# One step of delay for the second half of a layernorm: splitting `p2_pre2ln` in the attention stage of a fused gated-attention and MLP kernel

## The chip, the cores and the metric

The kernel runs on the 8 cores of one Trainium2 chip. Each core computes one of the 8 sequences of the batch (4096 tokens of width 1024), with all weights for itself, and no core waits for another. The metric is the device time of the slowest core, in microseconds; lower is better.

## What is computed

The reference is a gated attention layer, a residual and a layernorm, then a two-layer MLP, a residual and a layernorm (cut to what matters):

```python
normed = layernorm(x) * norm_g + norm_b
v, gate = split(silu(normed @ W_h + b_h))          # 2048 wide each
qk = silu(normed @ W_qk + b_qk)                    # 128 wide, then four scaled heads
sim = quad_q @ quad_k.T / 256 + rel_pos_bias       # in groups of 256 tokens
quad_out = square(relu(sim)) @ v
lin_out = lin_q @ (lin_k.T @ v / n)
attn = (gate * (quad_out + lin_out)) @ W_o + b_o + x
x2 = layernorm(x + attn)
out = layernorm(x2 + relu(x2 @ W1 + b1) @ W2 + b2)
```

## The kernel before

The kernel is written engine by engine: each engine has one function with its instructions in program order, and the engines meet by counting semaphores. `wge(engine, "c_name", n)` lets an engine wait until the counter has reached n. Nothing reorders this by itself, so the order of the calls in each function is the schedule.

There are three stages. The first computes v, the gate and the query and key heads, and spills them to HBM. The second, which the change touches, runs over NT = 32 tiles of 128 tokens (step `tau`; two tiles are one attention group g). The third is the MLP, over 8 groups of 4 tiles.

In the second stage each step does these things.

- **TensorE** (`emit_tensor`, loop `for tau in range(NT)`): `_emit_x2T(tau - 3)` transposes the normalized tile x2bf of three steps back (8 small matmuls, line 828); `p2_quad(tau)` makes the attention output of this tile (12 matmuls, lines 723 and 727); in even steps `p2_sim` makes the scores of the next group (line 706); `p2_gatedT(tau - 1)` transposes the gated tile (16 small matmuls in four banks of four, line 741; the third bank waits until ScalarE has copied out the first); `p2_Wo(tau - 1)` is the projection, two passes of 1 + 16 matmuls (lines 757 and 762).
- **VectorE** (`emit_vector`): in even steps `p2_simb` (scores plus bias, line 1236), in odd steps `p2_attnT` (square, line 1243); `p2_gated(tau)` (gate times attention output, four operations, line 1255); `p2_pre2ln(tau - 1)`. That last one adds the residual to both passes of Wo of tile tau - 1 (lines 1266 and 1272), sums the row (line 1276), waits for ScalarE's sum of squares, runs the six small operations of `smalls_a` (lines 1160 to 1171), waits for ScalarE's square root (`c_s2a`), and then does one small operation (`smalls_b`, line 1176) and writes x2bf (line 1283).
- **ScalarE** (`emit_scalar`): `_emit_xfmev(tau - 3)` copies the transposed x2bf out (line 1076) and sends it off; `p2_sqrt(tau - 2)` (line 1006); in even steps `p2_relu` (line 979, needs `p2_simb`); `p2_gfmev(tau - 1)` copies the transposed gated tile out in four casts (line 991); two loads of the gate; `p2_x2f(tau - 2)` writes the normalized tile in float32 (line 1013) and sends it off; `p2_ln2sq(tau - 1)` squares and sums (line 999).

Two waits tie the stage together. The transpose of x2bf waits for the tile it reads:

```python
    def _emit_x2T(tn, tau):
        wge(tn, "c_x2bf", tau + 1)
        wge(tn, "c_gtev", min(4 * (tau + 1) + 4, 4 * NT))
        wge(tn, "c_p2h", min(tau + 2, NT))
```

and the residual add waits for the projection of its own tile:

```python
            wge(ve, "c_x2f", u - 1)
            wge(ve, "c_womm", 2 * u + 1)
```

Of the kernel before, what the change touches and what calls it, by code (L numbers as in the profile page):

```python
# [61 lines left out]
def build_program(NT=32, dbg=False, phases=3):  # L62
# [221 lines left out]
    def wge(eng, nm, v):  # L284
        if v > 0:
            eng.wait_ge(S[nm], v)
# [546 lines left out]
    def emit_scalar(sc):  # L833
# [89 lines left out]
        for t in range(NT):  # L923
# [12 lines left out]
            u = t + L  # L936
# [27 lines left out]
        def load_gate_half(k):  # L964
            u, h = divmod(k, 2)
            kp = k - 3
            if kp >= 0:
                tp, hp = divmod(kp, 2)
                wge(sc, "c_gated", 4 * tp + 2 * (hp + 1))
            D["g2"].issue(sc, T["g2"][:, (k % 3) * DM:(k % 3 + 1) * DM],  # L970
                          g_sp[u * 128:(u + 1) * 128, h * DM:(h + 1) * DM])
# [3 lines left out]
        def p2_relu(gg):  # L975
            if not (0 <= gg < NG):
                return
            wge(sc, "c_simb", gg + 1)
            sc.activation(T["sims"][:, (gg % 2) * 512:(gg % 2 + 1) * 512],
                          T["sims"][:, (gg % 2) * 512:(gg % 2 + 1) * 512],  # L980
                          AF.Relu).then_inc(S["c_relu"], 1)

        def p2_gfmev(u):
            if not (0 <= u < NT):
                return
            for b in range(4):
                wge(sc, "c_gtmm", 4 * u + b + 1)
                if b == 0:
                    wge(sc, "c_womm", 2 * u - 2)
                bank = 1024 if b % 2 == 0 else 512  # L990
                sc.copy(T["gfm"][:, (u % 2) * HID + b * 512:(u % 2) * HID + (b + 1) * 512],  # L991
                        E0[:, bank:bank + 512]).then_inc(S["c_gtev"], 1)

        def p2_ln2sq(u):
            if not (0 <= u < NT):
                return
            wge(sc, "c_pre2", u + 1)
            wge(sc, "c_sqst", NT + u)
            sc.activation(T["sq2"][:], T["pre2"][:, (u % 2) * DM:(u % 2 + 1) * DM],  # L999
                          AF.Square, accum_out=T["sumsq"][:, u:u + 1]).then_inc(S["c_sqst"], 1)  # L1000

        def p2_sqrt(u):
            if not (0 <= u < NT):
                return
            wge(sc, "c_v2a", u + 1)
            sc.activation(T["s_all"][:, u:u + 1], T["rcp"][:, u:u + 1], AF.Sqrt).then_inc(S["c_s2a"], 1)

        def p2_x2f(u):
            if not (0 <= u < NT):
                return  # L1010
            wge(sc, "c_v2b", u + 1)
            D["x2o"].wait(sc, u - 2)
            sc.activation(T["x2f"][:, (u % 2) * DM:(u % 2 + 1) * DM],
                          T["pre2"][:, (u % 2) * DM:(u % 2 + 1) * DM],
                          AF.Identity, bias=T["nms"][:, u:u + 1],
                          scale=T["s_all"][:, u:u + 1]).then_inc(S["c_x2f"], 1)
            wge(sc, "c_x2f", u + 1)
            D["x2o"].issue(sc, x2_sp[u * 128:(u + 1) * 128, :],
                           T["x2f"][:, (u % 2) * DM:(u % 2 + 1) * DM])

        p2_relu(0)
        for tau in range(NT):
            g = tau // 2
            _emit_xfmev(sc, tau - 3)
            p2_sqrt(tau - 2)
            if tau % 2 == 0:
                p2_relu(g + 1)
            p2_gfmev(tau - 1)
            for k in (2 * tau + 3, 2 * tau + 4):
                if k < 2 * NT:  # L1030
                    load_gate_half(k)
            p2_x2f(tau - 2)
            p2_ln2sq(tau - 1)
        _emit_xfmev(sc, NT - 3)
        p2_sqrt(NT - 2)
        p2_gfmev(NT - 1)
        p2_ln2sq(NT - 1)
        p2_sqrt(NT - 1)
        p2_x2f(NT - 2)
# [29 lines left out]
    def _emit_xfmev(sc, tau):  # L1069
        if tau < 0:  # L1070
            return
        D["xfmo"].wait(sc, tau - 2)
        for b in range(2):
            wge(sc, "c_x2T", 2 * tau + b + 1)
            bank = 1536 if b == 0 else 512
            sc.copy(T["xfmt"][:, (tau % 2) * DM + b * 512:(tau % 2) * DM + (b + 1) * 512],
                    E0[:, bank:bank + 512]).then_inc(S["c_xfmev"], 1)
        wge(sc, "c_xfmev", 2 * tau + 2)
        D["xfmo"].issue(sc, xfm_sp[tau, :, :],
                        T["xfmt"][:, (tau % 2) * DM:(tau % 2 + 1) * DM])  # L1080
# [3 lines left out]
    def emit_vector(ve):  # L1084
# [3 lines left out]
        def vch(inst):  # L1088
            inst.then_inc(S["vq"], 1)
            vqn[0] += 1  # L1090
            return inst

        def vsync():
            if vqn[0] > 0:
                ve.wait_ge(S["vq"], vqn[0])
# [61 lines left out]
        def smalls_a(lo, n):  # L1157
            cols = (slice(None), slice(lo, lo + n))
            vsync()
            vch(ve.tensor_scalar(T["mu"][cols], T["sums"][cols], 1.0 / DM, None, ALU.mult))  # L1160
            vsync()
            vch(ve.tensor_scalar(T["nmu"][cols], T["mu"][cols], -1.0, None, ALU.mult))
            vsync()
            vch(ve.tensor_tensor(T["veps"][cols], T["mu"][cols], T["mu"][cols], ALU.mult))
            vsync()
            vch(ve.scalar_tensor_tensor(T["veps"][cols], T["sumsq"][cols], 1.0 / DM,
                                        T["veps"][cols], ALU.mult, ALU.subtract))
            vsync()
            vch(ve.tensor_scalar(T["veps"][cols], T["veps"][cols], EPS, None, ALU.add))
            vsync()  # L1170
            return ve.reciprocal(T["rcp"][cols], T["veps"][cols])

        def smalls_b(lo, n):
            cols = (slice(None), slice(lo, lo + n))
            vsync()
            return ve.tensor_tensor(T["nms"][cols], T["nmu"][cols], T["s_all"][cols], ALU.mult)
# [12 lines left out]
        for t in range(NT):  # L1189
            u = t + L  # L1190
# [40 lines left out]
        def p2_simb(gg):  # L1231
            if not (0 <= gg < NG):
                return
            wge(ve, "c_sim", gg + 1)
            wge(ve, "c_relu", gg - 1)
            ve.tensor_tensor(T["sims"][:, (gg % 2) * 512:(gg % 2 + 1) * 512],
                             E0[:, 0:512], T["biasT"][:], ALU.add).then_inc(S["c_simb"], 1)
# [18 lines left out]
                                 E1[:, b * 512:(b + 1) * 512],  # L1256
                                 T["g2"][:, gsl:gsl + 512], ALU.mult).then_inc(S["c_gated"], 1)

        def p2_pre2ln(u):
            if not (0 <= u < NT):  # L1260
                return
            D["x2"].wait(ve, u)
            wge(ve, "c_x2bf", u - 1)
            wge(ve, "c_x2f", u - 1)
            wge(ve, "c_womm", 2 * u + 1)
            ve.scalar_tensor_tensor(T["pre2"][:, (u % 2) * DM:(u % 2) * DM + 512],
                                    T["x2t"][:, (u % 2) * DM:(u % 2) * DM + 512],
                                    2.0, E0[:, 1536:2048], ALU.mult, ALU.add).then_inc(S["c_p2h"], 1)
            wge(ve, "c_womm", 2 * u + 2)
            wge(ve, "c_p2h", u + 1)  # L1270
            vsync()
            ve.scalar_tensor_tensor(T["pre2"][:, (u % 2) * DM + 512:(u % 2) * DM + 1024],  # L1272
                                    T["x2t"][:, (u % 2) * DM + 512:(u % 2) * DM + 1024],
                                    2.0, E0[:, 0:512], ALU.mult, ALU.add).then_inc(S["c_pre2"], 1)
            wge(ve, "c_pre2", u + 1)
            vch(ve.reduce_sum(T["sums"][:, u:u + 1], T["pre2"][:, (u % 2) * DM:(u % 2 + 1) * DM], axis=AX))  # L1276
            wge(ve, "c_sqst", NT + u + 1)
            smalls_a(u, 1).then_inc(S["c_v2a"], 1)
            wge(ve, "c_s2a", u + 1)
            smalls_b(u, 1).then_inc(S["c_v2b"], 1)  # L1280
            vsync()
            wge(ve, "c_x2T", 2 * u - 2)
            ve.tensor_scalar(T["x2bf"][:, (u % 2) * DM:(u % 2 + 1) * DM],
                             T["pre2"][:, (u % 2) * DM:(u % 2 + 1) * DM],
                             T["nmu"][:, u:u + 1], T["s_all"][:, u:u + 1],
                             ALU.add, ALU.mult).then_inc(S["c_x2bf"], 1)
# [3 lines left out]
        for tau in range(NT):  # L1290
            g = tau // 2
            if tau % 2 == 0:
                p2_simb(g + 1)
            else:
                p2_attnT(g + 1)
            p2_gated(tau)
            p2_pre2ln(tau - 1)
        p2_pre2ln(NT - 1)

        if phases < 3:  # L1300
            return
# [81 lines left out]
```

## Time and profile before

| | us |
|---|---|
| median of 2 runs | 2436.83 |
| fastest and slowest of them | 2425.04 to 2448.61 |
| the profiled execution | 2423.54 |
| span of its slowest core (core 1) | 2422.0 |
| spans of all 8 cores | 2404.9 to 2422.0 |
| TensorE busy | 2018.8 |
| ScalarE busy | 769.8 |
| VectorE busy | 529.1 |

The profile is of one execution, on its slowest core. The busy time of a matmul is modelled and overlaps with its neighbours, so the time of a stretch is better read from when its instructions start. The granted clock of TensorE is a share of 2.4 GHz: 1.00 is the upper level and 0.50 the lower one, 1.2 GHz. The second stage reaches from about 860 to 1400 us of the span.

### The profile page before, as it was taken

The numbers are of one execution on the slowest core, as the hardware profiler recorded it, in microseconds if no ns is written. First come the engines' busy times: TensorE is split into PE (matmuls) and PEld (weight loads), VectorE is DVE, ScalarE is ACT, GpSimd is POOL, SyncE is SP. The second block draws the span as 40 slices with busy tenths as digits, with TensorE's granted clock in tenths as the row PEclk, the third lists the DMA queues.
The fourth block names the chain that finished last, engine by engine and source line by source line (L and its number), as shares of the span: only waits on it lengthen the run. The fifth ranks groups of instructions, "written<-read, shape, count | busy, mean of one in ns | idle before, by whom it ended". The sixth has DMA issues, their size and how long they took to land.

```text
span 2422.0 us, 28168 instructions; the slowest of 8 cores (2404.9 to 2422.0 us)
## 1 busy us (share of the span) xinstructions
PE 2018.8 (83%) x9498; PEld 862.5 (36%) x9498; DVE 529.1 (22%) x1118; ACT 769.8 (32%) x1256; POOL 96.8 (4%) x178
## 2 busy tenths in 40 slices
PE   0258999999999928888888869999999999998988
PEld 0013333333333313333333424344333434343433
DVE  0211212222221114444444401101010101020202
ACT  1344444444433303333333322222222222222231
POOL 1000111111111100000000000000000000000000
PEclk9968999999999968899999989999999999999999
DMA  9812443544434495666666362011111111120201
GB/s 164 135 46 83 133 124 119 137 133 128 135 101 109 112 283 161 189 187 196 189 198 195 106 187 62 38 44 44 44 44 44 44 44 44 35 70 1 70 1 52
DMA packets 125203, 256.27 MB, mean 106 GB/s; under 512 B 57629, under 2 KB 66150, under 8 KB 123016
## 3 DMA queue, kind: packets, MB, share of 16 engines
q1 hardware_dynamic: 80792, 129.40, 17.1%
q10 hardware_dynamic: 27648, 92.29, 11.2%
q0 software_dynamic: 16624, 32.79, 8.8%
q8 instruction: 80, 1.31, 0.2%
q14 instruction: 59, 0.48, 0.1%
HBM read 188.64 MB, written 112.20 MB: 124 GB/s over the span
## 4 chain that ended last, share of the span: by engine, by line
PE 76%; ACT 7%; DVE 6%; DMA 5%; issue 5%; SPq 1%; DVEq 1%; ACTq 0%
PE E L639 20%; PE E L811 19%; PE E L794 17%; PE E L762 10%; PE E L636 4%; ACT h L1051 2%; DMA xt<-x 2%; ACT wh L906 2%; DVE sums L1276 2%; PE E L658 1%; PE E L741 1%; PE E L757 1%; ACT vt L888 1%; DVE pre L1272 1%; DMA w<-w1bf_sp 1%
## 5 line engine op out<-in xcount | busy, mean ns | idle before, releaser
L794 PE MATMUL E<-xfm,w 128*128 128x512 bf16 x2048 | 461.9, 384 | 74.5 <-ACT h L1051 60.4
L639 PE MATMUL E<-wh,nfm 128*128 128x512 bf16 x2048 | 505.8, 391 | 0.0
L811 PE MATMUL E<-w,h 128*128 128x512 bf16 x2048 | 453.2, 379 | 0.0
L794 PEld LDWEIGHTS E<-xfm,w 128*128 128x128 bf16 x2048 | 198.6, 99 | 336.4 <-issue 113.5
L811 PEld LDWEIGHTS E<-w,h 128*128 128x128 bf16 x2048 | 195.2, 98 | 241.1 <-issue 14.6
L1051 ACT ACTIVATE h<-E,b_fm 128x512 bf16<-128x512 f32 x256 | 173.7, 687 | 319.9 <-PE E L794 319.9
L639 PEld LDWEIGHTS E<-wh,nfm 128*128 128x128 bf16 x2048 | 183.1, 99 | 253.6 <-issue 80.7
L762 PE MATMUL E<-wo,gfm 128*128 128x512 bf16 x1024 | 256.0, 408 | 0.0
L1309 DVE TENSOR_TENSOR pre<-E,x2r 128x1024 f32<-128x1024 f32 x32 | 39.2, 1224 | 866.3 <-PE E L811 866.3
L636 PE MATMUL E<-bh_eff_bf,ones 1*128 1x512 bf16 x256 | 100.3, 392 | 89.4 <-ACT vt L888 45.3
L895 ACT ACTIVATE gt<-E 128x512 f32<-128x512 f32 x128 | 76.5, 597 | 247.9 <-PE E L639 247.9
L1058 ACT ACTIVATE sq<-pre 128x1024 bf16<-128x1024 f32 x32 | 33.8, 1057 | 369.0 <-DVE pre L1309 369.0
L762 PEld LDWEIGHTS E<-wo,gfm 128*128 128x128 bf16 x1024 | 100.9, 104 | 140.9 <-issue 49.0
L741 PE MATMUL E<-ident,gtm 128*128 128x128 bf16 x512 | 46.9, 229 | 73.4 <-ACT gfm L991 61.5
L1225 DVE TENSOR_TENSOR linkv<-linkv,E 128x2048 f32<-128x2048 f32 x31 | 70.9, 2288 | 168.7 <-PE E L658 168.7
L723 PE MATMUL E<-v,attnT 128*128 128x512 bf16 x256 | 79.8, 394 | 31.1 <-DMA v<-v_sp 29.6
L888 ACT ACTIVATE vt<-E 128x512 bf16<-128x512 f32 x128 | 72.3, 596 | 90.5 <-PE E L639 90.4
L999 ACT ACTIVATE sq<-pre 128x1024 bf16<-128x1024 f32 x32 | 33.8, 1057 | 207.5 <-DVE pre L1272 170.6
L636 PEld LDWEIGHTS E<-bh_eff_bf,ones 1*128 1x128 bf16 x256 | 23.4, 91 | 176.2 <-issue 173.2
L1255 DVE TENSOR_TENSOR gtm<-E,g 128x512 bf16<-128x512 f32 x128 | 79.2, 679 | 9.0 <-DMA g<-g_sp 9.0
L601 PE MATMUL E<-ident,n 128*128 128x128 bf16 x128 | 13.1, 227 | 71.7 <-ACT n L858 71.7
L991 ACT CAST gfm<-E 128x512 bf16<-128x512 f32 x128 | 69.1, 586 | 9.2 <-PE E L741 5.2
(110 smaller groups left out, 1185.2 us busy)
## 6 DMA issues: line engine op xcount, KB each, us to landing
g_sp<-gt ACTq DMA_DIRECT2D x64, 512.0 KB, 3.0
g<-g_sp ACTq DMA_DIRECT2D x64, 512.0 KB, 5.9
xt<-x SPq DMA_DIRECT2D x32, 512.0 KB, 5.4
v_sp<-vt SPq DMA_DIRECT2D x32, 512.0 KB, 3.0
v<-v_sp SPq DMA_DIRECT2D x32, 512.0 KB, 5.3
x2t<-x SPq DMA_DIRECT2D x32, 512.0 KB, 4.2
x_sp<-x2f ACTq DMA_DIRECT2D x32, 512.0 KB, 5.5
x2r<-x_sp SPq DMA_DIRECT2D x32, 512.0 KB, 4.1
```

What stands on the lines that cost most here:

```text
L636: tn.matmul(pslc, T["ones1"][:], T["bh_eff_bf"][0:1, s * 512:(s + 1) * 512], start=True, stop=False)
L639: mm = tn.matmul(pslc, T["nfm"][:, sl2 + c * 128:sl2 + (c + 1) * 128], T["wh"][:, c * 2 * HID + s * 512:c * 2 * HID + (s + 1) * 512], star ...
L723: tn.matmul(ps, T["attnT"][:, a0:a0 + 128], T["v2"][:, (vtile % 3) * HID + b * 512:(vtile % 3) * HID + (b + 1) * 512], start=(j == 0), sto ...
L741: mm = tn.matmul(E0[:, bank + k * 128:bank + (k + 1) * 128], T["gtm"][:, (u % 2) * HID + ch * 128:(u % 2) * HID + (ch + 1) * 128], ID, sta ...
L762: mm = tn.matmul(ps, T["gfm"][:, (u % 2) * HID + k * 128:(u % 2) * HID + (k + 1) * 128], T["wo"][:, k * DM + h * 512:k * DM + (h + 1) * 51 ...
L794: mm = tn.matmul(ps, T["w1"][:, dc * 4096 + ci * 128:dc * 4096 + (ci + 1) * 128], T["xfm3"][:, (Ti % 2) * 4 * DM + dc * 512:(Ti % 2) * 4 * ...
L811: mm = tn.matmul(ps, T["h1"][:, ci * 512 + tt * 128:ci * 512 + (tt + 1) * 128], T["w2"][:, ci * DM + h * 512:ci * DM + (h + 1) * 512], sta ...
L888: sc.activation(T["vt"][:, (t % 2) * HID + s * 512:(t % 2) * HID + (s + 1) * 512], src_, AF.Silu).then_inc(S["c_hvev"], 1)
L895: sc.activation(T["gt"][:, gslot + (s % 2) * 512:gslot + (s % 2) * 512 + 512], src_, AF.Silu).then_inc(S["c_hvev"], 1)
L1051: sc.activation(T["h1"][:, ci * 512:(ci + 1) * 512], E0[:, (ci % 4) * 512:(ci % 4 + 1) * 512], AF.Relu, bias=T["b1_fm"][:, ci:ci + 1]).the ...
L1225: ve.tensor_tensor(T["linkv"][:], T["linkv"][:], E1[:, :], ALU.add).then_inc(S["c_lkvadd"], 1)
L1255: ve.tensor_tensor(T["gtm"][:, (tau % 2) * HID + b * 512:(tau % 2) * HID + (b + 1) * 512], E1[:, b * 512:(b + 1) * 512], T["g2"][:, gsl:gs ...
```

## The change

VectorE's `p2_pre2ln` is cut in two at the wait for the square root. The first part, `p2_pre2ln_a(tau - 1)`, stays in its place. The second, `p2_pre2ln_b` (wait for the square root, the small operation, x2bf), is called behind it for the tile before: `p2_pre2ln_b(tau - 2)`. On ScalarE `p2_x2f` moves back by one tile too, from tau - 2 to tau - 3. TensorE's order and all waits stay as they are; behind the loop the calls that are left over are added.

```diff
@@ emit_scalar
-            p2_x2f(tau - 2)
+            p2_x2f(tau - 3)
             p2_ln2sq(tau - 1)
         _emit_xfmev(sc, NT - 3)
         p2_sqrt(NT - 2)
         p2_gfmev(NT - 1)
+        p2_x2f(NT - 3)
         p2_ln2sq(NT - 1)
@@ emit_vector
-        def p2_pre2ln(u):
+        def p2_pre2ln_a(u):
@@
             wge(ve, "c_sqst", NT + u + 1)
             smalls_a(u, 1).then_inc(S["c_v2a"], 1)
+
+        def p2_pre2ln_b(u):
+            if not (0 <= u < NT):
+                return
             wge(ve, "c_s2a", u + 1)
             smalls_b(u, 1).then_inc(S["c_v2b"], 1)
             vsync()
@@
             p2_gated(tau)
-            p2_pre2ln(tau - 1)
-        p2_pre2ln(NT - 1)
+            p2_pre2ln_a(tau - 1)
+            p2_pre2ln_b(tau - 2)
+        p2_pre2ln_a(NT - 1)
+        p2_pre2ln_b(NT - 2)
+        p2_pre2ln_b(NT - 1)
```

## Rows read from the trace of the kernel before

**Rows 1.** The page, parts 1 and 4: busy time; the chain that ended last.

```profile
PE 2018.8 (83%) x9498; PEld 862.5 (36%) x9498; DVE 529.1 (22%) x1118; ACT 769.8 (32%) x1256; POOL 96.8 (4%) x178
...
PE 76%; ACT 7%; DVE 6%; DMA 5%; issue 5%; SPq 1%; DVEq 1%; ACTq 0%
```

**Rows 2.** Timeline of TensorE: start, us, engine, line, tiles, count [idle before, releaser].

```profile
1206.00 3.63 PE L762 MATMUL E<-wo,gfm 128*128 128x512 bf16 x16
1209.47 0.61 PE L828 MATMUL E<-ident,x2bf 128*128 128x128 bf16 x8
...
1212.97 0.61 PE L741 MATMUL E<-ident,gtm 128*128 128x128 bf16 x8 [0.30 <-ACT xfmt L1076]
1214.46 0.87 PE L741 MATMUL E<-ident,gtm 128*128 128x128 bf16 x8 [0.89 <-ACT gfm L991]
...
1222.93 0.61 PE L828 MATMUL E<-ident,x2bf 128*128 128x128 bf16 x8
...
1225.96 0.38 PE L706 MATMUL E<-qq,qkk 128*128 128x256 bf16 x2
...
1230.56 0.87 PE L741 MATMUL E<-ident,gtm 128*128 128x128 bf16 x8 [3.53 <-ACT gfm L991]
```

**Rows 3.** Timeline of VectorE over the same two steps.

```profile
1209.88 0.69 DVE L1272 SCALAR_TENSOR_TENSOR pre<-x2t,E 128x512 f32<-128x512 f32 x1 [3.33 <-PE E L762]
1210.67 1.22 DVE L1276 TENSOR_REDUCE sums<-pre 128x1 f32<-128x1024 f32 x1
...
1213.34 0.16 DVE L1171 RECIPROCAL rcp<-veps 128x1 f32<-128x1 f32 x1
1213.97 0.16 DVE L1176 TENSOR_TENSOR nms<-nmu,s_all 128x1 f32<-128x1 f32 x1 [0.47 <-ACT s_all L1006]
1214.15 0.81 DVE L1283 TENSOR_SCALAR x2bf<-pre,nmu,s_all 128x1024 bf16<-128x1024 f32 x1
...
1228.53 0.68 DVE L1236 TENSOR_TENSOR sims<-E,biasT 128x512 f32<-128x512 f32 x1
```

**Rows 4.** Timeline of ScalarE over the same two steps.

```profile
1210.71 1.06 ACT L999 ACTIVATE sq<-pre 128x1024 bf16<-128x1024 f32 x1 [7.83 <-DVE pre L1272]
...
1211.77 1.05 ACT L1076 CAST xfmt<-E 128x512 bf16<-128x512 f32 x2
...
1213.73 2.28 ACT L991 CAST gfm<-E 128x512 bf16<-128x512 f32 x4
...
1232.61 1.24 ACT L1013 ACTIVATE x2f<-pre,nms,s_all 128x1024 f32<-128x1024 f32 x1 [0.51 <-issue]
```

**Rows 5.** Timeline of TensorE: a resumption, first and last gap of even steps, step 32.

```profile
909.28 1.01 PE L723 MATMUL E<-v,attnT 128*128 128x512 bf16 x2 [25.76 <-DMA v<-v_sp]
...
947.82 1.07 PE L741 MATMUL E<-ident,gtm 128*128 128x128 bf16 x8 [3.33 <-ACT gfm L991]
...
1323.49 1.07 PE L741 MATMUL E<-ident,gtm 128*128 128x128 bf16 x8 [3.33 <-ACT gfm L991]
...
1380.68 1.07 PE L741 MATMUL E<-ident,gtm 128*128 128x128 bf16 x8 [0.48 <-ACT gfm L991]
```

**Rows 6.** Windows of TensorE: from:to, length, PE busy (x), granted clock, DMA share, GB/s.

```profile
909.28:914.07 4.79, 4.79 (x12) 0.50 0.05 18
926.93:1375.68 448.75, 381.30 (x2057) 0.94 0.60 187
940.38:957.86 17.48, 13.96 (x73) 0.90 0.66 191
971.32:990.38 19.06, 15.54 (x73) 0.82 0.55 162
1375.68:1391.04 15.36, 11.99 (x60) 0.78 0.04 17
1379.18:1385.10 5.92, 5.44 (x24) 0.50 0.12 44
1413.44:1419.24 5.80, 5.80 (x14) 0.50 0.61 138
```

## The prediction

> **What bounds the kernel now.** I read the page's busy times and its chain of waits first: TensorE is busy for 83% of the span and carries 76% of the chain that ended last [rows 1]. So the question for this change is only what it does to the gaps of TensorE, and only in the second stage. I then read TensorE's timeline there, where a step of `tau` begins with the transpose of x2bf (line 828). Call that start S. An odd step runs from S = 1209.47 to the next S = 1222.93, 13.46 us [rows 2]. Its gaps are small: 0.30 us before the transposes of the gated tile, and 0.89 us before the third bank of them, which starts at S+4.99. From that third bank to the next S it is 8.47 us of dense work (1214.46 to 1222.93) in every step.
>
> In an even step the third bank comes later, at S+7.44 (947.82 in the step that begins at 940.38 [rows 5, 6]; S+7.63 in the step of [rows 2]), after a gap of 3.33 us. ScalarE's cast of the first bank stands behind its relu, that behind VectorE's `p2_simb` (line 1236), and that behind x2bf, which VectorE has just written (x2bf ends at 1214.96 in the odd step; its twin in the even step is followed by line 1236 at 1228.53 [rows 3]). There are 13 such gaps, one in each even step from 4 to 28, the first and the last of them in [rows 5]. In steps 30 and 32 there are no further scores to make.
>
> The even step costs more than its gap. At the upper clock it would take 7.44 + 8.47 = 15.91 us. The 29 steps from 926.93 to 1375.68 took 448.75 us [rows 6]; 16 steps at 13.46 and 13 at 15.91 make 422.2. The other 26.5 us is work at the lower clock: the step from 971.32 took 19.06 us at a mean granted clock of 0.82 [rows 6], 3.15 more than 15.91. The mean loss is 2.0 us for each gap of 3.33 us. Step 32, from 1375.68 to 1391.04, took 15.36 us [rows 6]; its third bank came at S+5.00 (1380.68 [rows 5]), so at full clock it is 5.00 + 8.47 = 13.47 us, and 1.9 us more was lost there: 28.4 us in the stage.
>
> **The change, the half that looks good.** VectorE no longer stands between `smalls_a` and the root (0.47 us [rows 3]), and what it does for the next group starts earlier. By itself this is worth something only in even steps, where TensorE waits for line 1236 through ScalarE. ScalarE's `p2_x2f(tau - 3)` costs the same 1.24 us in the same place as before [rows 4]. VectorE's next residual add waits for it, but that add also waits for the first pass of Wo. In the even step that begins at 1222.93 x2f ends at 1233.85, S+10.9 [rows 2, 4]. The second pass takes some 3.9 us (3.47 from 1206.00 to the next S [rows 2], and its first matmul), and at full clock the step ends at 7.63 + 8.47 = S+16.1, so the first pass ends no earlier than S+12.2. I cost this move at nothing; the pass hides it. If ScalarE came 2 us later, that add would be late.
>
> **The change, the half that is late next.** TensorE begins step tau with x2bf of tile tau - 3. Before, VectorE wrote that tile early in step tau - 1 of TensorE, most of a step ahead. Now it writes it behind `p2_pre2ln_a(tau - 2)`. And that part waits for both passes of Wo of tile tau - 2, which are the last thing that TensorE does in step tau - 1. So TensorE ends Wo and wants to begin with line 828, for a tile that VectorE will write only after it has worked off the Wo result just made. TensorE is in order: behind the waiting transpose stand quad, the scores, the gated transposes and Wo, which is everything.
>
> How long? All offsets are from the S at which the transpose started before (1209.47) [rows 2, 3]. The second residual add starts at +0.41, the row sum at +1.20, the reciprocal that ends `smalls_a` at +3.87. The small operation of `p2_pre2ln_b` has its root by now, so it can follow in the 0.18 us that lie between lines 1176 and 1283: +4.05. Then x2bf at +4.23, and its end, 0.81 later, at +5.04. The hand-over from VectorE to TensorE has no row. The nearest are ScalarE to TensorE (the first cast of 1213.73, a quarter of 2.28, ends at 1214.30, and the bank starts at 1214.46: 0.16) and TensorE to VectorE (Wo ends at 1209.63, the add starts at 1209.88: 0.25). I take 0.16; the ends 0 and 0.25 move the sum by -5 and +3 us. The transpose starts at S+5.20. That gap of 5.20 us comes at the head of each step from 3 to 32: 30 times.
>
> Part of it is won back in the same step.
>
> - Odd steps, and step 30 (16 of the 29). The gated transposes could have started at S+3.20 but for the 0.30 us for ScalarE's cast, which stood behind its square (starts at +1.24, cast from +2.30 to +3.35) [rows 4]. Now the square is long over and the casts follow the transpose at once (end near +6.9), so the transposes go at 5.20 + 3.20 = 8.40. The third bank came 1.49 us later because the cast waited for the root. I take 1.35 now: four small matmuls 0.4 (eight took 0.61), hand-over 0.25, cast 0.57, hand-over 0.16 (1.38 in all, and I round down for what overlaps). Third bank at 9.75, step 9.75 + 8.47 = 18.22 instead of 13.46: +4.76.
> - Even steps with scores (13). The scores end at S+3.41 (1225.96 + 0.38) [rows 2], now at S+8.61; with 0.25 of hand-over line 1236 runs at S+8.86, at once, since VectorE is idle from +5.04. From line 1236 to the third bank it was 2.03 us (1228.53 to 1230.56) [rows 2, 3], so the bank is at 10.89 and the step takes 19.36 instead of 15.91: +3.45. Here 1.75 us of the 5.20 come back, and that is all that the shorter path to line 1236 gives.
> - Step 32 has no quad to cover the casts. They end near 5.20 + 0.4 + 0.25 + 1.05 = 6.9, the transposes go at 7.05, the third bank at 8.4 instead of 5.00: +3.4.
> - Behind the loop the last tile needs x2bf of both tiles. The one for tile 30 fits into the wait for the root of tile 31; x2f starts about 0.2 us later than before. +0.2.
>
> At full clock: 16 x 4.76 + 13 x 3.45 + 3.4 + 0.2 = 124.6 us.
>
> **The clock term.** Gaps of 3.33 us already dropped the clock each time; 5.20 us in each step will do so 30 times. What a drop costs is the half-speed time after work resumes, half of which is lost. The nearest rows are resumptions after gaps with dense work behind: half clock for 4.79 us from 909.28, for 5.80 us from 1413.44, and for 5.92 us from 1379.18 (with a small gap in it) [rows 6], so 2.4 to 2.95 us lost. The bounds are 1.5 us (the even step from 940.38, the shortest kind, took 17.48 us [rows 6] where 15.91 would do) and 3.15 us (the step of 19.06). I take 2.9, the row with the longest dense stretch. 30 x 2.9 = 87, and the 28.4 of before go: +58.6 us. By the bounds this term is +17 to +66.
>
> The Trainium skill (TensorE: Matmul & The Clock Gate, Part 1) holds that for modelling, the ramp penalty is under 1% of a typical kernel's span. The rows of this stage alone show 28.4 us lost, 1.2% of 2422.0. By the page's rule the 87 would shrink to at most 24 us, and the sum would be near 2544.
>
> **The sum.** 2423.5 (the profiled execution) + 124.6 + 58.6 = 2606.7, say 2607 us. The two runs of before have a median of 2436.8, 13 us above the profiled one, which I keep for the upper end.
>
> **The rivals.**
>
> 1. *The stall costs little clock* (8 in 100). The clock falls early in the gap of 5.20 us and is back when work resumes, or soon after. For it: TensorE is idle through part of any half-speed stretch that begins in the gap. Against it: after the gap of 25.76 us [rows 5] and at the two other resumptions of [rows 6] the clock was still down when work began, and stayed so for 5 to 6 us. It gives a clock term of -28 to -5 (losses of 0 to 0.8 us for each stall): 2520 to 2544 us. This is also where the page's rule of under 1% would put it.
> 2. *The wait never binds, and the gain is all that stays* (2 in 100). This is the other side. If x2bf of tile tau - 3 were ready at S, line 1236 would run at the end of the scores, S+3.66 instead of S+5.40, and 13 steps would save about 1.75 us and, with gaps of 1.6 us, most of their clock loss of 26.5: near 2423.5 - 23 - 26 = 2374 us. It decides only if VectorE ends x2bf by S, 5.0 us sooner than the chain of six rows allows, or if the tile that TensorE wants is an older one. I count indices: step tau of TensorE wants count tau - 2 of `c_x2bf`, and the (tau - 2)th is tile tau - 3, in VectorE's step tau - 1, behind the Wo of step tau - 1. Almost excluded.
> 3. *The clock stays down* (4 in 100). With a gap in every step TensorE may not get back up. Each step has some 12 us of work at full clock (13.46 less the gaps of 0.30 and 0.89), so up to 12 us more for 30 steps: towards 2423.5 + 124.6 + 360 - 28 = 2880 us. Against it: the clock came back after every gap so far, even the longest.
> 4. *The stall is shorter* (6 in 100): a hand-over or the small operations are quicker beside an idle TensorE, by about 1 us, so 30 us less at most, 2575 with the same clock.
>
> **How the numbers follow.** The forecast itself has 80 in 100. Its own spread is the clock term (17 to 66 around 58.6, so -42 to +8), the hand-over (-5 to +3), and up to +13 for the level of the runs, with a little left for DMA and step-to-step phase: 2560 to 2635. Rival 4 lies inside it. The range 2555 to 2640 holds a little over 8 in 10. A measurement of this kernel can tell about 2% (49 us) from no change. Rivals 1, 3, 4 and the forecast are all slower by more: 0.97. Faster is rival 2: 0.02. Within 2%: 0.01.
>
> **What the profile after would show.** Each step: line 828 carries an idle time of about 5.2 us put down to x2bf, line 1283, 30 times, about 156 us. VectorE's x2bf starts 0.9 us after the reciprocal and ends just before line 828. The gap before the third bank in even steps falls from 3.33 to near 2 us, and `s_all` no longer releases nms. Steps take about 21 us (odd) and 22 us (even). The granted clock of the stage falls from 0.94 [rows 6] towards 0.85, and the first and third stages keep their times. I would be wrong if line 828 did not wait, or if the clock were up again when it starts.

## The result and the profile after

The changed kernel is slower: it took 2591 to 2598 us, and the ratio to the kernel before is 1.0655, with a 95% interval of 1.0603 to 1.0707. Forecast was 2607 us. In 8 of its 14 executions one die or both showed a lower granted clock, as at times with most kernels here, so all times and ratios are of executions without that, and the profile is read on core 7, whose die was undisturbed (span 2594.2 us), against core 1 of before (2422.0 us).

Where the 172.2 us are, by windows: from 860 us to the transpose of step 3 it is 66.93 us before and 77.12 after (+10.2). The 29 steps from there to the transpose of step 32 take 448.75 us [rows 6] and now 612.35 (+163.6). The rest, with the whole MLP, takes 1046.3 and 1044.7.

Of the 10.2 us, 5.5 are the stall ahead of step 3. The other 4.7 were there before the second stage began: the last matmuls of the first stage start at 843.92 on core 1 of before and at 848.60 on core 7 of after.

```profile
843.92 1.90 PE L639 MATMUL E<-wh,nfm 128*128 128x512 bf16 x8
```

```profile
848.60 1.90 PE L639 MATMUL E<-wh,nfm 128*128 128x512 bf16 x8
```

In the kernel before alone this start lies between 837.48 and 845.16 on the 8 cores, so most of this part is a difference between cores, not the work of the change.

Four windows of TensorE in the changed kernel (from:to, length, busy, granted clock, DMA share, GB/s): the 29 steps, the last 3.43 us of one stall, the start of the step behind it, and the same step's rest.

```profile
937.12:1549.47 612.35, 418.86 (x2056) 0.85 0.44 136
...
1082.50:1085.93 3.43, 0.00 (x0) 0.53 0.86 303
1085.93:1089.85 3.92, 3.92 (x16) 0.54 0.21 79
```

```profile
1089.85:1105.45 15.60, 10.23 (x57) 1.00 0.41 129
```

Then what line 828 waits for in the whole kernel after. Before, the only idle time there was 6.73 us ahead of the last tile, for a copy.

```profile
  DVE x2bf L1288: 167.0, 31
```

And one step end in both engines' timelines, after (lines of VectorE are 1 to 5 higher than before).

```profile
1080.84 0.69 DVE L1273 SCALAR_TENSOR_TENSOR pre<-x2t,E 128x512 f32<-128x512 f32 x1 [3.33 <-PE E L762]
1081.62 1.22 DVE L1277 TENSOR_REDUCE sums<-pre 128x1 f32<-128x1024 f32 x1
...
1084.30 0.16 DVE L1172 RECIPROCAL rcp<-veps 128x1 f32<-128x1 f32 x1
1084.47 0.16 DVE L1177 TENSOR_TENSOR nms<-nmu,s_all 128x1 f32<-128x1 f32 x1
1084.65 0.81 DVE L1288 TENSOR_SCALAR x2bf<-pre,nmu,s_all 128x1024 bf16<-128x1024 f32 x1
```

```profile
1085.93 1.01 PE L828 MATMUL E<-ident,x2bf 128*128 128x128 bf16 x8 [5.34 <-DVE x2bf L1288]
1090.73 0.38 PE L706 MATMUL E<-qq,qkk 128*128 128x256 bf16 x2
1090.95 0.61 PE L741 MATMUL E<-ident,gtm 128*128 128x128 bf16 x8
1093.32 0.87 PE L741 MATMUL E<-ident,gtm 128*128 128x128 bf16 x8 [1.76 <-ACT gfm L991]
```

VectorE takes the second pass of Wo at 1080.84, works through sum and small operations without a pause, no longer waits for the root (the 0.47 us ahead of nms in [rows 3] are gone), and writes x2bf until 1085.46. TensorE, whose last Wo matmul ended 0.25 us before VectorE's add began, starts line 828 only at 1085.93. The gap ahead of the third bank in this even step is 1.76 us, where it was 3.33 [rows 5]: the promised half is there too. It is the smaller one.

### The profile page after: what moved, and what is told of

It is laid out like the page before. It is cut to its first block, busy times and chain, and to the rows that moved or that the text cites. A ratio compares the mean times of both kernels' runs of the same rounds, so it can differ in the third digit from the quotient of the medians.

```text
span 2716.6 us, 28168 instructions; the slowest of 8 cores (2576.3 to 2716.6 us)
## 1 busy us (share of the span) xinstructions
PE 2191.4 (81%) x9498; PEld 908.6 (33%) x9498; DVE 535.1 (20%) x1118; ACT 773.8 (28%) x1256; POOL 96.8 (4%) x178
## 4 chain that ended last, share of the span: by engine, by line
PE 79%; ACT 5%; DVE 5%; DMA 5%; issue 4%; SPq 1%; DVEq 0%; ACTq 0%
PE E L811 19%; PE E L794 19%; PE E L639 18%; PE E L762 8%; PE E L723 3%; PE E L636 3%; ACT h L1052 2%; DMA xt<-x 2%; PE E L727 1%; DVE sums L1277 1%; ACT wh L906 1%; PE E L828 1%; PE E L741 1%; PE E L658 1%; DVE x2bf L1288 1%
## 5 line engine op out<-in xcount | busy, mean ns | idle before, releaser
L794 PE MATMUL E<-xfm,w 128*128 128x512 bf16 x2048 | 523.5, 421 | 68.4 <-ACT h L1052 54.4
L811 PE MATMUL E<-w,h 128*128 128x512 bf16 x2048 | 524.9, 422 | 0.0
L794 PEld LDWEIGHTS E<-xfm,w 128*128 128x128 bf16 x2048 | 212.3, 105 | 378.1 <-issue 310.8
L811 PEld LDWEIGHTS E<-w,h 128*128 128x128 bf16 x2048 | 210.9, 105 | 295.0 <-issue 238.3
L762 PE MATMUL E<-wo,gfm 128*128 128x512 bf16 x1024 | 237.0, 385 | 0.0
L828 PE MATMUL E<-ident,x2bf 128*128 128x128 bf16 x256 | 32.4, 306 | 167.7 <-DVE x2bf L1288 166.8
L723 PE MATMUL E<-v,attnT 128*128 128x512 bf16 x256 | 116.1, 550 | 30.6 <-DMA v<-v_sp 23.7
L828 PEld LDWEIGHTS E<-ident,x2bf 128*128 128x128 bf16 x256 | 24.8, 138 | 182.3 <-issue 182.3
```

What stands on the lines that cost most here:

```text
L723: tn.matmul(ps, T["attnT"][:, a0:a0 + 128], T["v2"][:, (vtile % 3) * HID + b * 512:(vtile % 3) * HID + (b + 1) * 512], start=(j == 0), sto ...
L762: mm = tn.matmul(ps, T["gfm"][:, (u % 2) * HID + k * 128:(u % 2) * HID + (k + 1) * 128], T["wo"][:, k * DM + h * 512:k * DM + (h + 1) * 51 ...
L794: mm = tn.matmul(ps, T["w1"][:, dc * 4096 + ci * 128:dc * 4096 + (ci + 1) * 128], T["xfm3"][:, (Ti % 2) * 4 * DM + dc * 512:(Ti % 2) * 4 * ...
L811: mm = tn.matmul(ps, T["h1"][:, ci * 512 + tt * 128:ci * 512 + (tt + 1) * 128], T["w2"][:, ci * DM + h * 512:ci * DM + (h + 1) * 512], sta ...
L828: mm = tn.matmul(E0[:, bank + k * 128:bank + (k + 1) * 128], T["x2bf"][:, (tau % 2) * DM + c * 128:(tau % 2) * DM + (c + 1) * 128], T["ide ...
```

## Experiments

Each ratio is to the kernel before on the same chip, with its 95% interval.

### ScalarE's part alone

```diff
--- before
-            p2_x2f(tau - 2)
+            p2_x2f(tau - 3)
```

(and the call behind the loop; VectorE as before)

> The change on ScalarE alone (x2f one tile later), VectorE as before. My theory puts nothing on this move: x2f has the same length in the same place, and the residual add that waits for it also waits for the first pass of Wo. Expected within 0.3% of before, near 2424 us, with line 828 without a stall. The rival, that the later x2f and its store hold VectorE or the DMA queue and carry part of the loss, expects 1% or more above before, up to 2590.

Measured: 0.9998 (0.9987 to 1.0009), about 2426 us. The move of x2f alone costs nothing, and line 828 does not wait for x2bf, so the loss comes with VectorE's part of the change.

### x2bf ahead of the wait for Wo

```diff
--- changed
-            p2_pre2ln_a(tau - 1)
             p2_pre2ln_b(tau - 2)
+            p2_pre2ln_a(tau - 1)
```

(and the same swap behind the loop)

> The changed kernel with two calls swapped: in each step x2bf of tile tau - 2 is written ahead of the residual add of tile tau - 1 and so ahead of the wait for Wo, instead of behind it. My theory says that the whole loss is the place of x2bf behind that wait: the stall of 5.3 us at line 828 is gone in all 30 steps, and line 1236 runs as soon as the scores are there, so the gap of 3.33 us in 13 even steps falls to about 1.6 and most of the clock loss of 26.5 us with it: 2424 - 23 - 26 = 2375 us, and no less than 2400 if the clock still falls. The rival, that splitting the chain itself costs (x2f or the square root late), expects it at or above 2424.

Measured: 0.9873 (0.9854 to 0.9892), 2391 to 2396 us. Swapping two calls takes away the whole loss and 1.3% more. Line 828 waits for x2bf nowhere. My number was 19 us too low, though. VectorE's timeline on core 3 (the step starts at 1233.01):

```profile
1236.88 0.16 DVE L1172 RECIPROCAL rcp<-veps 128x1 f32<-128x1 f32 x1
1237.05 0.69 DVE L1237 TENSOR_TENSOR sims<-E,biasT 128x512 f32<-128x512 f32 x1
1237.66 2.47 DVE L1256 TENSOR_TENSOR gtm<-E,g 128x512 bf16<-128x512 f32 x4
1240.05 0.15 DVE L1177 TENSOR_TENSOR nms<-nmu,s_all 128x1 f32<-128x1 f32 x1
1240.12 0.81 DVE L1288 TENSOR_SCALAR x2bf<-pre,nmu,s_all 128x1024 bf16<-128x1024 f32 x1
```

The scores' bias (line 1236 of before) runs right behind the reciprocal, at S+4.04 and not at S+3.66 when the scores are done: the small operations are now what it waits for, and the gap ahead of the third bank is 1.97 us, not 1.6. So an even step gains 7.44 - 6.08 = 1.4 us (13 of them, 18 us), and most of the rest is clock. x2bf is written at S+7.1, a good 6 us ahead of the next step's start: there it is covered.

The bias is the smaller part of the 19 us: 13 x 0.4 = 5 us. The 29 steps took 416.28 us on this core, where 16 x 13.46 + 13 x 14.54 = 404.4 would be full clock, so about 12 of the 26.5 us are still lost, some 10 of them to the clock in six even steps. The gap of 1.97 us is the same in nearly every even step, but the clock fell in those 6 of the 13 and stayed up in the other 7; one of each (core 3, same columns as above, both with a gap of 1.97 us):

```profile
1029.03:1045.29 16.26, 14.11 (x73) 0.90 0.60 188
1233.01:1247.55 14.54, 12.38 (x74) 1.00 0.64 206
```

### The stall filled with work

```diff
--- changed, in _emit_x2T, the wait for x2bf moved behind
+        if tau <= NT - 3:
+            for _ in range(22):
+                tn.matmul(E0[:, 1536:2048], T["ident"][:], T["wo"][:, 0:512],
+                          start=True, stop=True)
         wge(tn, "c_x2bf", tau + 1)
```

> The changed kernel, with 22 extra 128x512 matmuls in each of the stalls at line 828, whose results are overwritten by the transposes. They take 22 x 0.216 = 4.8 us at the upper clock, so they end before x2bf is there and add no wait of their own. This separates the clock from the wait. The step lengths of the changed kernel on an undisturbed core (612.35 us for the 29 steps from line 828 of step 3 to that of step 32) leave about 60 us to the lower clock. If that is so, this kernel takes about 2591 - 60 = 2531 us, with a granted clock near 1.00 through the stage. If the loss were all wait, it stays at 2591. If the extra matmuls end late, line 828 starts more than 5.5 us after Wo and the time is above 2550.

Measured: 1.0404 (1.0379 to 1.0429), 2522 us: 660 matmuls more, and some 70 us faster than the changed kernel. Core 0:

```profile
931.57:1477.26 545.69, 494.68 (x2645) 1.00 0.47 153
```

```profile
1472.08 4.91 PE L825 MATMUL E<-wo,ident 128*128 128x512 bf16 x22
...
1476.30 0.81 DVE L1292 TENSOR_SCALAR x2bf<-pre,nmu,s_all 128x1024 bf16<-128x1024 f32 x1
...
1477.26 0.61 PE L832 MATMUL E<-ident,x2bf 128*128 128x128 bf16 x8 [0.27 <-DVE x2bf L1292]
```

The transpose (line 832 here) still waits for x2bf, so the wait itself is unchanged: 5.18 us from the place where it could start (1472.08) to its start. The same 29 steps take 545.69 us at a granted clock of 1.00. This splits the loss: 545.7 - 422.2 = 123.5 us are the wait (422.2 is the full-clock sum for the kernel before, worked out from its rows), and 612.35 - 545.69 = 66.7 us go with an idle TensorE, where the kernel before lost 26.5.

### A shorter stall

```diff
--- changed, in p2_pre2ln_a(u), behind the second residual add
+            if u < NT - 1:
+                p2_pre2ln_b(u - 1)
             wge(ve, "c_pre2", u + 1)
             vch(ve.reduce_sum(T["sums"][:, u:u + 1], ...))
```

> The changed kernel with x2bf of tile tau - 2 written right behind the second residual add of tile tau - 1, ahead of the row sum and the six small operations. It is still behind the wait for Wo, but the chain is shorter: the add starts at S+0.41 and takes 0.69, then 0.18, 0.18 and 0.81, and a hand-over: line 828 starts near S+2.4 in place of S+5.3. My theory expects the wait term to fall by 2.9 us in each of 30 steps, minus 1.0 us in the 13 even steps where line 1236 comes behind smalls_a later: about -80 us. If a gap of 2.3 us no longer drops the clock, the 60 us go too and it is near 2591 - 140 = 2450; if it drops it as before, near 2510. A rival by which the loss does not hang on the length of VectorE's chain expects 2591.

Measured: 1.0185 (1.0167 to 1.0203), about 2470 us, between the two numbers I gave. Three steps on core 7, first and third odd:

```profile
998.33:1013.55 15.22, 12.27 (x70) 1.00 0.66 198
1013.55:1031.74 18.19, 14.13 (x72) 0.91 0.50 161
1031.74:1046.96 15.22, 12.27 (x70) 1.00 0.68 204
```

The stall at line 828 is 2.20 us in nearly every step, so its length follows VectorE's chain. The odd steps of 3 to 29 all ran at 1.00, and 12 of the 13 even steps with scores between 0.83 and 0.91. The gap of 1.76 us ahead of the third bank, which only these even steps have, does not explain that: in the even step shown the clock was low from 1014.10, right behind the stall, and up again before that gap, whose end is at 1020.92 (in the four steps at 0.83 it fell once more behind the gap). And steps 30 and 31 have the stall and no gap of 1.76 us, and the clock fell in both:

```profile
1014.10:1017.50 3.40, 3.40 (x11) 0.51 0.85 276
1384.92:1401.82 16.90, 13.95 (x70) 0.90 0.32 110
1401.82:1418.76 16.94, 13.98 (x70) 0.90 0.20 76
```

So the clock term is not proportional to the wait, and a stall of 2.20 us sometimes costs clock and sometimes not. What decides it is not shown by these runs.

This run also says something on the hand-over from VectorE to TensorE. Ahead of the first of the three steps, with the granted clock at 1.00:

```profile
997.05 0.81 DVE L1290 TENSOR_SCALAR x2bf<-pre,nmu,s_all 128x1024 bf16<-128x1024 f32 x1
```

```profile
998.33 0.61 PE L828 MATMUL E<-ident,x2bf 128*128 128x128 bf16 x8 [2.20 <-DVE x2bf L1290]
```

From the end of x2bf (997.86) to the transpose it is 0.47 us.

### TensorE one tile later too

```diff
--- changed
-            _emit_x2T(tn, tau - 3)
+            _emit_x2T(tn, tau - 4)
-            _emit_xfmev(sc, tau - 3)
+            _emit_xfmev(sc, tau - 4)
```

(with the waits of `_emit_x2T`, `p2_gatedT` and `p2_Wo` on those buffers moved by one tile, and the calls behind the loop)

> The changed kernel, with TensorE's transpose of x2bf and ScalarE's copy of it one tile later as well (tau - 4 in place of tau - 3, and the waits on buffers moved along). VectorE's order is that of the changed kernel, x2bf behind the wait for Wo. My theory: the loss was that the producer moved a tile back and the consumer did not; now line 828 has no stall, and it comes out like the run in which x2bf stood ahead of the add, 2394 us, plus a few us for the longer tail: 2394 to 2400. The rival, that x2bf behind the add costs in itself by holding VectorE, expects clearly more, up to 2590.

> The same kernel as in the run with TensorE and its copy one tile later, for an interval: that run came to 2416 us where I had expected 2394 to 2400, because the gap in even steps was still 2.87 us: line 1236 stands behind x2bf on VectorE there as it did before, and only the wait for the root (0.5 us) is gone. By that reading this is 0.2 to 0.6% below before (13 steps by 0.5 us and little else); by the first expectation it would be 1.3% below.

Measured: 2416.5 us in one execution, and in the repeat 0.996 (0.9942 to 0.9978). VectorE's order is that of the changed kernel, and the loss is gone; one wait for x2bf is left, 4.9 us at the last tiles. So x2bf behind the wait for Wo does no harm by itself; it does harm because its reader stayed where it was. But my 2394 to 2400 was a miss. An even step of core 4 (from 1249.29):

```profile
1253.52 0.81 DVE L1290 TENSOR_SCALAR x2bf<-pre,nmu,s_all 128x1024 bf16<-128x1024 f32 x1
1254.24 0.69 DVE L1239 TENSOR_TENSOR sims<-E,biasT 128x512 f32<-128x512 f32 x1
```

```profile
1256.27 0.87 PE L741 MATMUL E<-ident,gtm 128*128 128x128 bf16 x8 [2.87 <-ACT gfm L992]
```

x2bf is of an older tile but stands in the same place, between the small operations and the bias. Only the 0.47 us for the root are saved, the gap is 2.87 us, and the clock still falls. With VectorE's order as written, and its reader moved along, the split gave 0.4%; the 1.3% of the swapped calls needed another order on VectorE.

### The clock term of the kernel before

```diff
--- before, in p2_gatedT, even steps 4 to 28, ahead of the third bank
+                if b == 2 and (u + 1) % 2 == 0 and 4 <= u + 1 < NT - 2:
+                    for _ in range(14):
+                        tn.matmul(E0[:, 1536:2048], T["ident"][:], T["wo"][:, 0:512],
+                                  start=True, stop=True)
```

> The kernel before, with 14 extra 128x512 matmuls in the gap of 3.33 us ahead of the third bank in 13 even steps (14 x 0.216 = 3.0 us, results overwritten). It measures the clock term of the kernel before, which I put at 26.5 us in those steps. Expected 2424 - 26 = 2398 us; without a clock term it would stay at 2424.

Measured: 0.9917 (0.9888 to 0.9945), 2402 to 2413 us. About 20 us of the 26 are there, and the interval (14 to 27 us) holds 26. On core 0 the 29 steps took 425.42 us at a clock of 1.00, where 422.2 was worked out: some 3 of the 26.5 us are small delays and not clock. On core 3, the slowest, the clock stayed up in the filled even steps, but fell in 6 odd steps. In the first of these the gaps of TensorE were 0.30 and 0.89 us, no more than in the odd steps at full clock:

```profile
918.55:1343.97 425.42, 393.00 (x2196) 1.00 0.64 197
```

```profile
955.82:970.96 15.14, 13.85 (x71) 0.89 0.71 220
```

### The relu behind the casts

```diff
--- before
-            if tau % 2 == 0:
-                p2_relu(g + 1)
             p2_gfmev(tau - 1)
+            if tau % 2 == 0:
+                p2_relu(g + 1)
```

> The kernel before, with ScalarE's relu (line 979) moved behind the four casts of the gated tile. The relu is wanted only by VectorE in the next step. Then the casts of an even step no longer wait for line 1236: the third bank comes near S+5.3 in place of S+7.44, 2.1 x 13 = 28 us, and the clock stays up, 26 us: about 2370 us. If the gap only moves (to the second pass of Wo, which waits for line 1236, or to the load of the gate), it stays above 2400.

Measured: 0.976 (0.9732 to 0.9789), 2368 us, against 2370 expected. Without any split an even step is as short as an odd one (1235.89 to 1249.36 is 13.47 us, core 7):

```profile
1240.89 0.87 PE L741 MATMUL E<-ident,gtm 128*128 128x128 bf16 x8 [0.90 <-ACT gfm L991]
```

```profile
1240.58 0.81 DVE L1283 TENSOR_SCALAR x2bf<-pre,nmu,s_all 128x1024 bf16<-128x1024 f32 x1
1241.31 0.68 DVE L1236 TENSOR_TENSOR sims<-E,biasT 128x512 f32<-128x512 f32 x1
```

The bias still stands behind x2bf and starts after the third bank of that step, and TensorE does not stand idle for it any more.

### Both, and the relu on the changed kernel

The same move of the relu, on top of the kernel with x2bf ahead of the wait, and on top of the changed kernel.

> Both: x2bf of tile tau - 2 ahead of the residual add, and the relu behind the casts. With the relu out of the way nobody on TensorE waits for VectorE in mid-step, so the split has nothing left to give: I expect it equal to the kernel before with the relu moved, about 2370 us, within 0.3%. The rival, that the wait for the square root on VectorE is worth something by itself, expects it 10 us or more faster.

Measured: 0.977 (0.9751 to 0.9789), 2370 to 2372 us: equal to the relu alone. The split was worth something only through the gap that the relu made.

> The changed kernel with the relu behind the casts, as in the run of the kernel before. The stall at line 828 stays, since it hangs on x2bf alone. The gap ahead of the third bank in 13 even steps falls from 1.76 to the 0.65 of odd steps: 13 x 1.1 = 14 us, so about 2577 us. If the two causes were one, the loss against before would go with it and the time come near 2424 or below.

Measured: 1.0604 (1.0572 to 1.0637), 2571 to 2575 us, against 2577 expected. The gap ahead of the third bank falls to 0.65 us, and the loss stays. Here x2bf holds up the transpose as in the changed kernel (core 3; there it was 167.0):

```profile
  DVE x2bf L1288: 166.9, 31
```

## Why the prediction was right, and where its size was off

- **TensorE waits at line 828, because x2bf now stands behind the Wo of the step's end.** Right, and shown from both sides: 167.0 us at that line, gone when x2bf is ahead of the wait, gone when TensorE reads a tile older, and down to 2.20 us per step when the chain is cut short.
- **Its length, 5.20 us.** The chain on VectorE was right to 0.02 us. The hand-over was 0.47 us (1085.46 to 1085.93), not 0.16, beyond the bound of 0.25 that I had set. With TensorE kept busy it was 0.15 (1477.11 to 1477.26) and the total 5.18. So what failed there was to take the hand-over from a row of another pair of engines, in which TensorE had been idle for only 0.89 us.
- **What comes back within the step.** Right: the third bank's gap falls to 0.65 us in odd steps and 1.76 in even ones. For the 29 steps I had 16 x 4.76 + 13 x 3.45 = 121 us; 123.5 is what the filled kernel, at full clock, took above 422.2.
- **ScalarE's move at nothing.** Right, 0.9998.
- **The clock term.** The mechanism was right, the size too large: 2.9 us for each stall, 84 for the 29 steps. Measured are 66.7 us, 2.3 for each stall, and 0.3 of those are the longer hand-over, so 2.0 are half-speed work. I took the length of half-speed work from resumptions of 5 to 6 us. Here, in the windows of the result, the mean clock was 0.53 in the last 3.43 us of the stall, 0.54 in the first 3.92 us of the step, and 1.00 after: about half of the low stretch had passed in the stall, where it costs nothing. That was what spoke for rival 1, and I gave it no share in the middle value. The lower bound of 1.5 and the upper of 3.15 hold it.
- **The kernel before's own clock loss, 26.5 us.** Consistent, if a little high: 20 us came back when its gaps were filled, with 14 to 27 in the interval, and some 3 us of it were not clock.
- **Rival 1, little loss to the clock, 2520 to 2544 us.** Wrong, and its price is known: with the clock kept up by extra work the kernel takes 2522 us. The Trainium skill (TensorE: Matmul & The Clock Gate, Part 1) puts the ramp penalty at under 1% of a typical kernel's span. The prediction took this as a bound on all ramps of the kernel together, by an estimate 24 us at most. The loss in this stage alone is 66.7 us, 2.6% of 2594.2, so it can't be read that way for a kernel that stalls in every step; one stall here costs 2.3 us beyond its wait, 0.1% of the span.
- **Rival 2, the other side, 2374 us.** It needed x2bf to be ready at S. With the two calls swapped it is, and the kernel takes 2394: faster than before, by less than I had worked out, for two reasons. The bias waits for the small operations (5 us), and gaps of about 2 us still let the clock fall in 6 of 13 even steps, so only about 15 of the 26.5 us came back.

Sum on the cores read here: +172.2 us, of +183 forecast: for the 29 steps the wait +123.5 (121 forecast) and the clock with the longer hand-over +40.2 (57.5 forecast), and +8.6 around them (some 5 forecast). Of these 8.6 us, 4.7 are the later end of the first stage on this core, whose code is the same in both kernels. Without them the forecast is 16 us too high, and its clock term alone 17; that the total came within 11 us is in part luck.

What stays open is what decides whether the clock falls in a gap: the same gap of 1.97 or 2.20 us cost clock in some steps and none in others.

## What to carry to other kernels

When half of an operation is moved back by one iteration, count for its reader too, in both engines' program order: what matters is not that the result is still a step ahead by index, but which wait the writer now stands behind. If that wait is for the last thing that the reader does before it reads, the whole chain of the writer is laid bare in every iteration. And ask first who really waits in the chain to be shortened: here one call on ScalarE (the relu, which nobody needed yet) held the casts that TensorE wanted, and moving it gave 2.4% without touching VectorE.

## What the runs showed of the hardware

- A hand-over from VectorE to TensorE took 0.47 us when TensorE had been idle for 5.3 us at the lower clock (changed kernel), 0.47 us as well when it had been idle for 2.20 us at a clock of 1.00 (the shorter stall), and 0.15 us when it had been idle for only 0.27 at full clock (the filled stall). So the clock does not make the difference; that the idle time does is likely, but was not tried by itself.
- A stall of 5.3 us in each step cost another 2.3 us for each, 0.3 of them the hand-over. Shorter gaps cost clock only at times: 1.97 us in 6 of 13 steps, and 2.20 us in 12 of 13 even steps with scores and in none of the odd steps up to 29. On one core the clock also fell in 6 odd steps, the first of them with gaps of 0.30 and 0.89 us only.
- Filling gaps with matmuls that nobody reads paid: 70 us in the changed kernel, 20 in the one before.
